# The first strip's t, added and turned by TensorE instead of VectorE and ScalarE, in a two-sided graph product

**Trace summary.** The page is one execution under the profiler, slowest core; times in us unless marked ns, Lnnn a source line. Parts: engine busy times, 40 slices in busy tenths (PEclk is TensorE's granted clock), DMA queues, the critical chain, the costliest instruction groups (busy, mean ns, idle before and its releaser), DMA issues.

```text
span 381.8 us, 9918 instructions
## 1 busy us (share of the span) xinstructions
PE 368.2 (96%) x4094; PEld 168.5 (44%) x4094; DVE 276.1 (72%) x270; ACT 214.4 (56%) x423; POOL 160.1 (42%) x165
## 2 busy tenths in 40 slices
PE   6898999999999999999999999999999999999992
PEld 6753545554545463334333333333343333635441
DVE  5997775998777676914992797299459928987436
ACT  4828755848546728128904960792388059573232
POOL 3899723614516426156024605150642336057005
PEclk9999999999999999999999999999999999999998
DMA  7999999999999999992999599979959995920003
GB/s 235 352 349 348 348 349 349 348 350 347 349 348 348 348 348 348 347 324 74 330 347 348 183 350 348 291 238 348 348 175 354 349 348 178 348 64 2 3 2 139
DMA packets 106080, 107.92 MB, mean 283 GB/s; under 512 B 2376, under 2 KB 104776, under 8 KB 106056
## 3 DMA queue, kind: packets, MB, share of 16 engines
q1 hardware_dynamic: 105760, 107.55, 88.2%
q10 hardware_dynamic: 296, 0.02, 0.1%
HBM read 106.25 MB, written 1.31 MB: 282 GB/s over the span
## 4 chain that ended last, share of the span: by engine, by line
PE 89%; SPq 4%; DMA 4%; DVE 2%; ACT 0%; issue 0%
PE banks L729 37%; PE banks L717 23%; PE banks L699 20%; PE banks L741 9%; DMA a_in<-in_adj_dram 4%; SPq L245 3%; DVE a_in L634 1%; PE banks L804 1%; SPq L237 1%; DVE var L626 0%; SPq L241 0%; SPq L240 0%; ACT a_in L463 0%; DVE a_in L638 0%; DVE a_in L621 0%
## 5 line engine op out<-in xcount | busy, mean ns | idle before, releaser
L546 DVE STREAM_TRANSPOSE at<-a_in 128x1024 f32<-128x1024 f32 x160 | 183.7, 1211 | 30.2 <-issue 23.2
L299 POOL TENSOR_TENSOR moved<-a_in,zero_sb 32x512 f32<-32x512 f32 x120 | 123.9, 1032 | 187.6 <-DMA a_in<-in_adj_dram 179.9
L729 PE MATMUL banks<-at,t_rep 32*64 32x512 f32 x2560 | 140.9, 589 | 0.0
L412 ACT COPY moved<-a_in 32x512 f32<-32x512 f32 x200 | 123.1, 616 | 20.9 <-DMA a_in<-in_adj_dram 16.1
L729 PEld LDWEIGHTS banks<-at,t_rep 32*64 32x64 f32 x2560 | 55.4, 132 | 83.7 <-issue 82.9
L699 PE MATMUL banks<-a_in,e_sb 128*64 128x256 f32 x800 | 88.8, 380 | 1.9 <-DMA a_in<-in_adj_dram 1.9
L717 PE MATMUL banks<-a_in,e_sb 128*64 128x512 f32 x400 | 86.7, 592 | 0.0
L424 ACT COPY tT_q<-tT_sb 32x256 f32<-32x256 f32 x160 | 64.5, 403 | 21.2 <-DVE tT_sb L559 17.7
L699 PEld LDWEIGHTS banks<-a_in,e_sb 128*64 128x64 f32 x800 | 56.5, 137 | 36.8 <-issue 6.6
L417 ACT COPY tT_hi<-banks 64x256 f32<-64x256 f32 x20 | 7.4, 369 | 98.2 <-PE banks L717 65.7
L717 PEld LDWEIGHTS banks<-a_in,e_sb 128*64 128x64 f32 x400 | 28.5, 137 | 57.4 <-issue 57.4
(11 more groups left out here) (51 smaller groups left out, 92.9 us busy)
## 6 DMA issues: line engine op xcount, KB each, us to landing
a_in<-in_adj_dram SPq DMA_DIRECT2D x100, 1024.0 KB, 9.8
resid<-in_x_dram SPq DMA_DIRECT2D x5, 256.0 KB, 4.0
out_dram<-a_in SPq DMA_DIRECT2D x5, 256.0 KB, 2.0
at<-in_L_gnn_W_u_dram SPq DMA_DIRECT2D x2, 16.0 KB, 3.5
at<-in_L_gnn_W_i_dram SPq DMA_DIRECT2D x2, 16.0 KB, 3.1
at<-in_L_gnn_par_u_dram ACTq DMA_DIRECT2D x1, 0.0 KB
at<-in_L_gnn_par_i_dram ACTq DMA_DIRECT2D x1, 0.0 KB
at<-in_L_gnn_diag_u_dram ACTq DMA_DIRECT2D x1, 8.0 KB, 3.9
```

The lines of the kernel that those rows point to most:

```text
L299: gp.tensor_tensor(dst, src, zero, ALU.subtract).then_inc(last_moved[b], 1)
L412: s.copy(dst, src).then_inc(last_moved[b], 1)
L546: v.transpose(dst, src).then_inc(turned[b][g], TURN // 2)
L729: ins = t.matmul(acc[h * D:(h + 1) * D, a, :], t_rep[a * Q:(a + 1) * Q, b, (k - a) % KQ, :], rows, start=(begin and k == 0), stop=(end and ...
```

**Timings so far.**

| what | value |
|---|---|
| median of 3 runs | 383.6 us (383.52 to 383.67) |
| profiled execution, own time | 383.6 us |
| its span | 381.8 us |
| PE busy | 368.2 us (96%) |
| DVE busy | 276.1 us (72%) |
| ACT busy | 214.4 us (56%) |
| POOL busy | 160.1 us (42%) |
| chain that ended last | PE 89%, SP queue 4%, DMA 4%, DVE 2% |
| granted TensorE clock, mean | 0.996 |

**Task.**

```python
# x: 5120 x 64, adj: 5120 x 5120, all float32; d is diag_u / diag_i, 2048 user rows and 3072 item rows
h = relu(layernorm(x))
e = concat([par_u[0] * par_u[1] * (diag_u[:, None] * h[:2048] @ W_u) + h[:2048],
            par_i[0] * par_i[1] * (diag_i[:, None] * h[2048:] @ W_i) + h[2048:]])
y = adj @ (adj.T @ e)
out = x + (y - mean(y)) * rsqrt(var(y) + 1e-5) * gamma + beta + h
```

**Modification.** For strip 0 alone, ScalarE copies the whole bank of the projection (both halves, 128 x 256) twice side by side into `tT_sb`, TensorE multiplies eight windows of 128 of its columns with two unit matrices stacked on each other, which adds the halves and transposes them into the bank `turn1`, and ScalarE copies this into `t_rep`. `two_units` is made by GpSimd at the start. One chunk of strip 1's projection instead of two stands before strip 0's product. The other strips go as before, with their counts of semaphores lowered by strip 0's share.

```diff
@@ gpsimd
+                pool.wait_ge(ident_made, 1)
+                gp.tensor_tensor(two_units, ident[:, 0:D], ident[:, D:P], ALU.add).then_inc(two_units_made, 1)
                 pool.wait_ge(diag_made, 2)
@@ scalar
-                copy_hi(0, 0)
-                spread(0)
+                act.wait_ge(projected[0][LAST], TURN)
+                for w in range(2):
+                    s.copy(tT_sb[:, w, :], tT_bank(0, False)).then_inc(t0_copied, 1)
+                act.wait_ge(t0_turned, 1)
+                s.copy(t_rep[:, 0, :, :].rearrange("p k d -> p (k d)"), turn1).then_inc(t_made, 1)
@@ vector
                 turn_chunk(0, 0, 2)
-                add_halves(0, 0)
                 turn_chunk(0, 0, 3)
-                turn_t(0, 0)
 
                 dve.wait_ge(x_plus_h, CHUNKS)
+                dve.wait_ge(t0_turned, 1)
@@ tensor
+                pe.wait_ge(two_units_made, 1)
+                both = tT_sb[:, :, :].rearrange("p w n -> p (w n)")
+                for n in range(KQ):
+                    pe.wait_ge(t0_copied, 1 if n * Q + P <= W else 2)
+                    ins = t.matmul(turn1[:, n * D:(n + 1) * D], both[:, n * Q:n * Q + P], two_units, start=True, stop=True)
+                ins.then_inc(t0_turned, 1)
                 project_chunk(0, 1, 0)
-                project_chunk(0, 1, 1)
                 pe.wait_ge(t_made, 1)
                 apply_rows4(0, 0, begin=True)
-                for c in range(2, CHUNKS):
+                for c in range(1, CHUNKS):
                     project_chunk(0, 1, c)
                 apply_last(0, 0, begin=True)
```

More of the change, by code:

```diff
@@ L113, in gnn_kernel @@
         ones = cut(first, at_, P); at_ += P
+        two_units = cut(first, at_, D); at_ += D
         par2_sb = cut(first, at_, 2); at_ += 2
@@ L148, in gnn_kernel @@
         ident_made = sem("ident_made")
+        two_units_made = sem("two_units_made")
+        t0_copied = sem("t0_copied")
+        t0_turned = sem("t0_turned")
         center_made = sem("center_made")
@@ L419, in spread @@
                 def spread(st):
-                    act.wait_ge(tT_made, st + 1)
+                    act.wait_ge(tT_made, st)
                     both = tT_sb[:, :, :].rearrange("p w n -> p (w n)")
@@ L553, in add_halves @@
                 def add_halves(st, b, wide=False):
-                    dve.wait_ge(tT_hi_copied, st + 1)
+                    dve.wait_ge(tT_hi_copied, st)
                     def twice(t):
@@ L562, in turn_t @@
                 def turn_t(st, b):
-                    dve.wait_ge(tT_spread, (st + 1) * 2 * QUADRANTS)
+                    dve.wait_ge(tT_spread, st * 2 * QUADRANTS)
                     src = tT_q[:, :, :].rearrange("p h (k j) -> p h k j", j=Q)
@@ L708, in project_wide @@
                 def project_wide(i):
-                    pe.wait_ge(tT_made, i * 2)
+                    pe.wait_ge(tT_made, i * 2 - 1)
                     for c in range(CHUNKS):
@@ L791, in _ @@
                     apply_last(i, 0)
-                pe.wait_ge(tT_made, WIDE_END * 2)
+                pe.wait_ge(tT_made, WIDE_END * 2 - 1)
                 project(WIDE_END, 0)
```

**Effect.** The edit hardly moved the run time (+0.24%).

The changed kernel takes 384.65 us (median of 9 runs, 384.23 to 385.38) where the kernel before takes 383.69 us (median of 9, 383.49 to 384.85). The ratio is 1.0024, with a 95% interval of 1.0015 to 1.0032: slower by 0.24%. The interval leaves out 1, though the runs of the two kernels overlap at their ends.

What follows compares the result with a forecast made beforehand. TensorE was taken to bound the kernel from 30.41 us on. Idling of 0.5 us plus 1.8 us of products less 1.87 us of saved waits gave about 0.4 us later, 384.0 us, between 383.0 and 384.9.

Steps and rivals of the forecast that it cites:

- The sum of the changed stretch: Strips 0 and 1 on TensorE: 0.5 us idle plus 1.8 us products less 1.87 us waits, about 0.4 us later.
- TensorE bounds everything behind 30 us: From 30.41 us on TensorE sets the time; work taken from VectorE and ScalarE is worth nothing by itself.
- the products take 1.5 to 1.9 us: Strip 0's eight products with 64 moving columns, against 1.93 us for eight matmuls with twice the columns.
- the strongest way to a faster kernel: 64 moving columns set the pace: products about 1.0 us, sum -0.4 us, 383.2 us; faster by over 0.2% had chance 0.09.
- the wait for ScalarE's first copy is 0.5 us: After strip 0's projection ends at 26.59 us, TensorE idles 0.5 us for the copy starting at 26.66.
- the end moves by this sum alone: After strips 0 and 1 nothing stops TensorE but 0.3 us near the end, so their sum moves the end.

**Why the prediction was nearly right, and what it missed.**

The prediction was 384.0 us, in a range of 383.0 to 384.9, with no change beyond 0.2% as the likeliest outcome (chance 0.71, and 0.20 for slower than that). Measured were 384.65 us against 383.69, slower by 0.96 us: inside the range, but past the 0.2% by a little and more than twice the forecast loss of 0.4 us. The sum of the changed stretch was right; that the time still fell into the range with a second loss that had no term is owed to the width of the range.

The loss has two parts of about equal size. The first lies in the changed stretch: TensorE gives up two waits for loads and gets the products and a wait for ScalarE instead, a net loss of 0.39 us. The second lies 160 us later: in one pass of the wide projection (one pass over two strips) a load lands after TensorE wants it, which costs another 0.53 us. The runs point to the longer program of TensorE as what brings that wait about, by moving the fetch of a block of instructions in among those loads. The last 0.12 us between the two profiles are a later start of strip 0's projection.

- That TensorE bounds everything behind 30 us, so that work taken from VectorE and ScalarE is worth nothing: right. They were relieved of 1.5 and 2.3 us and the time rose. With four of the eight products left out the changed stretch shrank by 0.90 us (27.23 to 26.33), about their time. The order of the chunks is worth nothing either once the products are there: with two chunks ahead of the product again, the kernel took 384.52 us.
- That the products take 1.5 to 1.9 us: right, at the upper end, 1.90 us. The step to 64 moving columns brought next to nothing over the 128 of the group of matmuls ahead of strip 0's projection (1.90 against 1.93 us for sixteen passes). So the strongest way to a faster kernel, a pace set by the moving columns, did not happen. The Trainium skill, "TensorE: Matmul & The Clock Gate", section "LDWEIGHTS (loading the stationary operand)", puts the time of a weight load down to the columns of the weights, 107 ns for 128 by its formula. The 0.119 us a pass here are near that estimate, 11% above it; no run here changed the number of weight columns in these products.
- That the wait for ScalarE's first copy is 0.5 us: 0.59 us.
- That the sum of the stretch is 0.5 plus 1.8 less 1.87, about 0.4 us: right, partly by luck. From the start of strip 0's projection to its last product group the trace has 26.83 us before (17.74 to 44.57) and 27.23 us after (17.86 to 45.09). But the terms as measured give 0.59 plus 1.90 less 1.87, 0.62 us. The other 0.22 us came back in a place that the sum left out: the two chunks of strip 1 that stood between waits took 1.95 and 1.88 us, and without waits around them 1.87 and 1.74.
- That the end moves by this sum alone, since nothing later stops TensorE: this step failed. It took the absence of later waits in one profile for slack. The wide passes had only about 1.0 us of it: the second chunk of each is loaded only when VectorE has turned the same chunk of the pair of strips before (the largest wait of the loads' queue, 117.9 us in all), and in the kernel before it landed at 188.69 us for a TensorE that came to it at 189.71. In the changed kernel it landed 1.9 us later, at 190.56; TensorE waited 0.31 us for it and fell from 0.51 to 1.04 us behind.

What speaks for this cause of the second part: with the kernel before given eight matmuls in TensorE's idle times, so that its program is longer and strip 0's product only 0.17 us later, a wait of 0.21 us appeared in a wide pass and TensorE fell back by 0.43 us; the time was 384.07 us against 383.73, a ratio of 1.0007 whose interval (0.9998 to 1.0016) does not leave out 1. With the products kept and 16 warming transposes taken out instead, so that the program had its old length, no wide pass waited and TensorE's distance to the kernel before stayed at 1.42 us from 153 to 326 us. In all five profiles of kernels with a longer TensorE program (eight matmuls more, or four) a block of 16 KB was fetched at 185, 220 or 254 us, and TensorE's wait ended 5.1 or 5.2 us later; in the three of the old length that block came after 325 us, and two had no such wait. A block does no harm everywhere: all these kernels fetch others in or between the wide passes, the kernel before at 152.7, 170.3 and 177.8 us, with no wait behind them. At 152.7 us, for one, the next chunk to land was 3.5 us ahead of TensorE.

How the block holds the load up can be read from the trace in part. The end of a load is counted in sixteen steps. In the five profiles fifteen of the late load's steps came in time, and the last came 0.8 to 1.4 us behind the fifteenth; the block is one packet of 1.05 to 1.12 us, where most packets of the loads take 0.046 us. That fits a block that holds up one of the sixteen DMA engines that carry the load, but which engine carried the block is not in the trace.

The third kernel of the old length, the one before with one chunk instead of two ahead of strip 0's product and nothing else changed, waited 0.34 us at 300.9 us with no fetch near it. So the fetch is not the only thing that can make a load late, and part of the spread from run to run may be of this kind. The profiled runs are one for each kernel; how often the wait comes in the other runs is known only from their times.

The Trainium skill, "Runtime: NRT & Kernel Launch", section "Instruction fetch mechanics", says that instructions come in 16 KiB blocks over a DMA queue of the sequencer's own and that the cost of a block is mostly hidden. The size agrees (16,384 bytes a packet of that queue). TensorE was indeed not seen to wait for instructions in those passes, but it waited 0.20 to 0.37 us for the data beside them and fell back by 0.4 to 0.6 us.

The 0.12 us of the later start of strip 0's projection look like spread between executions: the kernel with the same products and the same work on GpSimd, but two chunks ahead of the product, started it at 17.70 us, earlier than the kernel before.

**What to carry to other kernels.**

Where one engine is busy 96% of the span, moving work onto it pays only for the waits that it fills: price the added passes at the pace of a group with weights of the same shape, and subtract the idle time that really goes. A profile that shows no wait does not say how near the next one is; in a loop, look for the load whose release hangs on the last consumer and compare its landing with the time at which it is wanted; here that gave 1.0 us. And a difference of half a microsecond can come from the mere length of an engine's program: a control with as many instructions, placed in idle time, tells it from the effect of the change.

**What the hardware showed that was not expected.**

- Sixteen passes of float32 matmuls with 128x128 weights took 1.90 us with 64 moving columns and 1.93 us with 128.
- A fetch of one 16 KB block within 1.5 us of the start of a wide pass (185, 220 or 254 us), among loads of 1 MB at about 350 GB/s, was followed by a load that came late for TensorE in five profiles of five, with waits of 0.20 to 0.37 us. Blocks fetched at 152.7, 170.3 and 177.8 us had no wait behind them.
- The block's one packet took 1.05 to 1.12 us, a 1 KB packet of a load mostly 0.046 us, and of the late load's sixteen counts only the last was late.
- In the profiled execution with the order of chunks changed alone, TensorE was idle for 3.0 us and then ran at a granted clock of 0.50 from 33 to 36 us; the product that took 7.12 us took 8.82 us, so the wait cost 1.7 us more than its length.
- With 14 instead of 30 warming transposes, the first transposes took 1.12 us for 0.66 while the record of the granted clock read 1.00.
